# Softmax over dense attention rows: marking empty rows behind the reciprocal, not by lower limits

## What was changed

The lower limit of -BIG/2 on the row maximum goes, and so does the limit of 1e-30 on the sum. For a row without edges the maximum is then near -1e30, the differences near 0 and the sum is positive. After the reciprocal, one instruction multiplies it by 1 where the row's maximum is above -BIG/2 and by 0 elsewhere. It reads `tops`, of which there are two copies; so the maximum of chunk k now waits until the instruction of chunk k-2 has read its copy.

```diff
@@ less_maximum(v)
                     dve.wait_ge(dense_out, v + 1)
+                    if k > 1:
+                        dve.wait_ge(den_in, v - 1)
                     link(total(top, dense_k, AX, largest))
-                    link(ts(top, top, -BIG / 2, None, ALU.max))
                     if k > 3:
                         dve.wait_ge(turned2, v - 3)
                     tt(x, dense_k, top[:, :, None].broadcast_to([P, NODES, N]), ALU.subtract).then_inc(less_max, 1)
@@ normaliser(v)
                     dve.wait_ge(exp_in, v + 1)
                     link(total(den, soft[k % 4][:, :, :], AX, ALU.add))
-                    link(ts(den, den, 1e-30, None, ALU.max))
-                    nc.vector.reciprocal(den, den).then_inc(den_in, 1)
+                    link(nc.vector.reciprocal(den, den))
+                    stt(den, tops[:, k % 2, :], -BIG / 2, den, ALU.is_gt, ALU.mult).then_inc(den_in, 1)
```

## The program it belongs to

```python
e = jnp.einsum('behd,hd->beh', leaky_relu(Qs + Kt, 0.2), a)
e = e + jnp.log(A0[src, dst] + EPS)[None, :, None]
e_t = e.transpose(1, 0, 2)
m = jax.ops.segment_max(e_t, src, num_segments=n)
ex = jnp.exp(e_t - m[src])
denom = jax.ops.segment_sum(ex, src, num_segments=n)
attn = ex / denom[src]
Vt = Xv[:, dst].transpose(1, 0, 2, 3)
Y = jax.ops.segment_sum(attn[..., None] * Vt, src, num_segments=n)
```

## The kernel as it stood

| | before |
|---|---|
| time, median of 3 runs | 2545.98 us (2541.63 to 2546.07) |
| profiled execution | 2543.57 us, span 2541.8 us |
| TensorE busy | 2089.6 us (82%) |
| VectorE busy | 1653.8 us (65%) |
| ScalarE busy | 1078.8 us (42%) |
| GpSimd busy | 275.0 us (11%) |
| softmax stretch, 1205.5 to 1217.5 us | VectorE busy 11.42 of 12.00 us, TensorE 10.97 |
| L1951, limit on the maximum | 32 times, 14.7 us in all, shortest 171 ns, median 556 ns |
| L1963, limit on the sum | 32 times, 7.0 us in all, mean 219 ns |
| L1964, reciprocal | 32 times, 6.5 us in all, mean 202 ns |

### One profiled run, no edit

How to read it: one execution, slowest core, us unless ns; L and a number is a source line. 1 busy time by engine, 2 the same in 40 slices (tenths; PEclk the granted TensorE clock), 3 DMA queues, 4 the chain that set the end, 5 groups by cost and what they waited for, 6 DMA issues and landing times. The chain is left out here.

```text
span 2541.8 us, 36482 instructions
## 1 busy us (share of the span) xinstructions
PE 2089.6 (82%) x12606; PEld 1189.6 (47%) x12606; DVE 1653.8 (65%) x4960; ACT 1078.8 (42%) x1972; POOL 275.0 (11%) x291
## 2 busy tenths in 40 slices
PE   5666113278988588989897998999999999999988
PEld 3443113255643444444435774444446666544446
DVE  5666888876579898686775766665544444344337
ACT  2222001013765454545554444864444444444337
POOL 0000000000048001010000112431110000000000
PEclk9999986689999599999997999999999999999999
DMA  7000000000000000000001233000000000000003
GB/s 253 1 1 1 0 34 34 1 1 1 1 1 1 27 2 1 1 1 1 1 1 45 100 107 126 0 17 0 0 0 34 0 0 0 17 0 0 0 0 133
DMA packets 21399, 60.03 MB, mean 24 GB/s; under 512 B 3924, under 2 KB 13012, under 8 KB 16916
## 3 DMA queue, kind: packets, MB, share of 16 engines
q1 hardware_dynamic: 19158, 50.01, 5.6%
q0 software_dynamic: 2112, 8.39, 1.0%
HBM read 43.69 MB, written 14.71 MB: 23 GB/s over the span
## 5 line engine op out<-in xcount | busy, mean ns | idle before, releaser
L2238 ACT ACTIVATE gate<-ps,lstm_bias,lstm_scale 128x512 f32<-128x512 f32 (+1 forms) x504 | 353.0, 723 | 373.4 <-PE ps L2204 352.6
L2204 PE MATMUL ps<-state,wh 128*128 128x512 f16 (+1 forms) x1728 | 322.4, 346 | 0.0
L2193 PE MATMUL ps<-T,wx 128*128 x1392 | 304.4, 377 | 0.5 <-ACTq L2246 0.5
L2193 PE MATMUL ps<-T,wx_first 128*128 x1632 | 282.4, 331 | 14.1 <-ACTq L2227 9.3
L2204 PEld LDWEIGHTS ps<-state,wh 128*128 128x128 f16 x1728 | 168.8, 98 | 147.9
L2272 DVE TENSOR_TENSOR gate<-gate 128x512 f32<-128x512 f32 (+1 forms) x72 | 44.0, 610 | 293.2 <-ACT gate L2238 285.1
L2193 PEld LDWEIGHTS ps<-T,wx_first 128*128 128x128 f16 x1632 | 156.7, 96 | 137.0 <-issue 22.1
L2193 PEld LDWEIGHTS ps<-T,wx 128*128 128x128 f16 x1392 | 133.1, 96 | 168.5 <-issue 1.0
L2303 POOL COPY T<-state 128x512 f16 (+1 forms) x144 | 121.7, 908 | 792.0 <-DVE state L2287 792.0
L2285 DVE SCALAR_TENSOR_TENSOR gate<-gate 128x512 f32<-128x512 f32 (+1 forms) x144 | 102.1, 709 | 95.6 <-ACT gate L2248 95.6
L424 PE MATMUL ps<-tab,big 64*64 64x64 f32 x12 | 2.8, 337 | 154.1 <-DVE big L692 154.1
(11 more groups left out here) (499 smaller groups left out, 3772.9 us busy)
## 6 DMA issues: line engine op xcount, KB each, us to landing
split_raw<-in_l_split SPq DMA_DIRECT2D x14, 1024.0 KB, 4.9
X<-in_x POOLq DMA_DIRECT2D x4, 2048.0 KB, 24.8
x_turned<-in_x_t SPq DMA_DIRECT2D x4, 2048.0 KB, 16.8
out<-end_done SPq DMA_DIRECT2D x16, 512.0 KB, 2.9
split<-split_halves SPq DMA_DIRECT2D x6, 1024.0 KB, 4.8
wh<-split SPq DMA_DIRECT2D x3, 1024.0 KB, 4.8
wx<-split SPq DMA_DIRECT2D x2, 1024.0 KB, 6.8
l_w<-in_l_w SPq DMA_DIRECT2D x2, 512.0 KB, 10.7
```

Of the source, the lines that this page charges most:

```text
L2193: mm = pe.matmul(bank, w_x[:, a, k, col:col + P], x, start=k == 0 and a + b == 0, stop=t == 0 and k == 1 and a == 1)
L2204: mm = pe.matmul(gate_bank(c, q), w_h[:, a, k, col:col + P], state[last][:, b, k, 0:C], start=False, stop=k == 1 and a == 1)
L2238: ins = nc.scalar.activation(gate[c][q][:, 0:C], ps[:, (c * 4 + q) * 512:(c * 4 + q) * 512 + C], ACT.Tanh if q == 2 else ACT.Sigmoid, bias ...
```

## Expected

The prediction took VectorE to set the pace in layer 2's softmax, busy 11.42 of 12.00 us. Savings of 2.9 us a block, 11.6 in all, less TensorE's take-back left some 9 us: 2536.5 us, range 2531.5 to 2542.5.

## Timing with the edit

About level: a run takes 0.39% less time than it did.

The changed kernel takes 2532.89 us (median of 6 runs, 2530.45 to 2536.58) against 2543.05 us before (6 runs, 2539.88 to 2546.07): a ratio of 0.9961, 95% interval 0.9948 to 0.9974, or 6.6 to 13.2 us less. The profiled execution has a span of 2530.6 us against 2541.8.

What follows compares the result with a forecast made beforehand.

Steps and rivals of the forecast that it cites:

- the limit is held until GpSimd is through: Layer 2 softmax: the limit on the maximum seems to wait for GpSimd's multiply, 0.56 us against 0.17, costing 14.7 us.
- the subtraction keeps its 0.69 us: Softmax loop: the subtraction, moving up into the limit's place beside GpSimd's multiply, was expected not to be stretched from 0.69 us.
- reciprocals as never stretched: Softmax loop: reductions and reciprocals beside GpSimd's multiply were said not to be stretched, unlike the limit.
- The saving of a turn: One softmax turn on VectorE: -0.59 for the limit on the maximum, +0.05 and about +0.15, leaving -0.38 us.
- the new instruction: Softmax turn: a three-operand instruction on 128x8 replacing the limit on the sum, about 0.22 + 0.03 us, so +0.05.
- The new wait: Softmax turn: it ends the overlap of reciprocal and next maximum, costing about +0.15 us.
- The count of turns: Each softmax block: six of eight turns save 2.3 us; with first chunks and end -2.9 us, -11.6 us in all.
- The end of the block: Last limit on the sum in a softmax block, 0.55 us beside GpSimd: another 0.3 us saved.
- TensorE turns no faster than about 2.6 us and takes some back, leaving 9 us,: Softmax loop: TensorE's groups overlap a little, so its estimated pace limits the gain to some 9 us.
- The rival: Softmax loop: TensorE's groups already set the pace; only block ends gain, about 3 us, 2543 us; no separate chance given.

## Afterwards

### Why the prediction was right, and which terms were off

The forecast was 2536.5 us (2531.5 to 2542.5), faster; 2532.89 us was measured. The forecast started from 2545.98 us, the median of the three runs then at hand, so it gave a gain of 9.5 us. By six runs the kernel before takes 2543.05 us, and the gain is 10.2 us (6.6 to 13.2).

**The main cause** is that a tiny limit on the row maximum, max(top, -BIG/2) on 128x8, was held by GpSimd's multiply. In the kernel before it took 0.17 us where GpSimd was idle and 0.56 us beside the multiply, and it stood on VectorE's chain, which set the pace of the loop. Its shortest form, from the timeline of the kernel before:

```profile
1199.20 0.17 DVE L1951 TENSOR_SCALAR top<-top 128x8 f32<-128x8 f32 x1
```

Leaving out this one instruction, and with it the marking of nodes without edges, brought 2533.4 us against 2541.39 us before (ratio 0.9967, interval 0.9955 to 0.9980); the whole change has 0.9961 (0.9948 to 0.9974). Two runs show the holding itself. With GpSimd multiplying only half of each chunk (0.61 us; the other half was left without its normalisation) and VectorE's code untouched, every limit took 0.17 us, the turn of the loop went from 2.91 to 2.52 us, a block from 23.59 to 21.39 us, and the one run took 2531.34 us. The 0.39 us that the turn lost are just those that the limit lost, so taking away the holding alone is enough for the whole gain. With a limit put back into the changed kernel, the limit ended within 0.03 us of the multiply's end, the turn was 2.90 us and the time 2541.75 us, as before the change.

**That the limit is held until GpSimd is through** was put as a guess, and was right. What decides who is held was left open by the forecast, and the first guess after it, that the tensor_scalar form is what matters, was wrong: as a scalar_tensor_tensor on two SBUF inputs the limit took 0.55 us and the kernel 2542.71 us. With one of the two inputs in PSUM, and put into the changed kernel, the same kind of instruction took 0.17 us wholly inside the multiply, the turn was 2.75 us and the kernel took 2536.53 us. The Trainium skill, "SBUF — State Buffer", section "Who interferes with whom", states this: VectorE and GpSimd share a port pair as an exclusive lock, which a tensor_scalar can take in its 2-port mode and an instruction with two SBUF inputs needs against a GpSimd instruction that reads SBUF, while a tensor_reduce never does. The traces agree in each case that occurs here: 0.56 and 0.55 us held, reductions of 0.64 to 0.69 us not held.

**That the subtraction keeps its 0.69 us** in the limit's place was right (0.69 us, started 0.29 us before the multiply's end). It reads the scores from PSUM and only the maximum from SBUF. Had it read both from SBUF, one would expect it to wait in the limit's stead; no run here shows that. The forecast gave reciprocals as never stretched although none ran beside the multiply in the kernel before; the changed kernel then showed one, at 0.20 us.

**The saving of a turn**, forecast as -0.38 us (its terms as written add to -0.39), was nearly right: 2.91 to 2.55 us, -0.36. By the starts in the two timelines the limit on the maximum gave 0.59 us and that on the sum 0.20; the distance from the reciprocal to the next maximum grew from 0.12 to 0.51 us, with the new instruction in it, and that from the maximum to what follows from 0.67 to 0.72. That is -0.79 + 0.44, where the forecast had +0.40. The new instruction, which multiplies the reciprocal by 1 or 0, takes 0.17 us itself, not 0.22. The new wait, by which a maximum starts only after that instruction, costs more than the 0.15 us forecast: with it relaxed by four copies of the maxima the turn was 2.36 us, 0.19 less.

**The count of turns** was off. The forecast took six full turns of a block, 0.20 us from each of the first two chunks and 0.3 us at the end: 2.9 us, and 11.6 us in all (its terms add to 3.0 and 11.9). The third block gave 2.12 us and all four 8.8 us, in these parts:

- Between the eight maxima only five distances are full turns (5 x 0.36 = 1.80 us).
- The distance from first to second maximum stayed 1.73 us, as VectorE now idled 0.31 us there for TensorE's scores.
- That from second to third fell only by 0.03 us (2.58 to 2.55). The plain limit went, but the new instruction and the new wait came in, which the forecast hadn't counted for this chunk.
- The end of the block gave 0.30 us. That this is the forecast figure is luck. Behind the eighth maximum the held limit went (-0.54), but 0.47 came back behind the subtraction: the next instruction, which works on the next block's input, now waited 0.39 us for ScalarE's copy of it. The limit on the last sum gave only 0.24, for the new instruction was held there in its turn, 0.27 us in place of 0.17. In the fourth block, where there is no next block and no such copy, the end gave 0.79 us.

**That TensorE turns no faster than about 2.6 us and takes some back, leaving 9 us,** was right on the pace. The total fits too, but in part by luck, as no working led from 2.6 us to 9, and the take-back came elsewhere than in the turns. TensorE's scores for successive chunks start 2.58 to 2.59 us apart in the changed kernel, against VectorE's 2.55; it was ahead far enough that VectorE never waited for it from the third chunk on. VectorE waited for it at the second chunk, and for ScalarE's copy at the end of the block. Where VectorE was made quicker still (2.32 us with the limit on the maximum left out, 2.36 us with four copies of the maxima), the pace settled at 2.58 us, so TensorE is the next limit in the loop. The last maximum then came 0.66 us earlier, and the wait for ScalarE's copy grew to 1.03 and 1.04 us.

**The rival**, that TensorE already set the pace because its groups add to 2.95 us, was wrong: those records overlap, and the distance from group to group in the changed kernel is 2.58 us.

**What stays open.** The medians differ by 10.2 us and the two traces by 11.2, of which 8.8 lie in the softmax. In the profiled executions the changed kernel reached the first block 2.1 us earlier, before any changed code, and then lost 1.6 us at its first scores. There a matmul took up to 631 ns in place of 379, and the granted clock was 0.59 and 0.55 in two stretches of 2 us from 964 us on, so mostly the lower of TensorE's two levels (1.2 GHz in place of 2.4); it was 1.00 in the kernel before at the same work, behind the same 0.79 us of idle time. The other 1.9 us lie between and behind the blocks, and no run ties them to the change; 8.8 us is inside the measured 6.6 to 13.2.

### What to carry to other kernels

Where VectorE and GpSimd run side by side, look for tiny VectorE instructions whose end coincides with GpSimd's and whose shortest time is far below the median: here their price was GpSimd's remaining time, not their size. Take them off the chain, give them an input from PSUM, or let a reduction or an instruction with a PSUM input stand in that place. Count the turns of a loop by the distances in the timeline, and read an engine's pace from the starts of its groups, not from the sum of their lengths. Look also at the ends of the loop: there another engine's queue, here ScalarE's, can take back what a faster turn gives.

### What the runs showed of the hardware that was not expected

- A scalar_tensor_tensor whose two SBUF inputs are the same tile of 8 elements is held as a tensor_scalar is: 0.55 us in place of 0.17.
- A held instruction ends at most about 0.03 us after the multiply's end (1209.83 against 1209.80, 1207.72 against 1207.69, 1216.12 against 1216.10), so what it cost here went by when it started: 0.56 us started 0.51 us into the multiply, 0.32 us started 0.75 us into it, 0.27 us started 0.79 us into it. One that started 0.51 us into the halved multiply of 0.61 us took its plain 0.17 us.
- GpSimd's multiply was never prolonged: it took 1.04 to 1.05 us in all runs at full size. In these traces no VectorE instruction of the kinds that were held was under way when a multiply began, so whether holding goes the other way too isn't shown.
